# Four-layer gated cross-attention kernel: where the second shift, the last routed adds and the layer-one side work are placed

**Profiler page.** How to read it: one execution, slowest core, us unless ns; L and a number is a source line. 1 busy time by engine, 2 the same in 40 slices (tenths; PEclk the granted TensorE clock), 3 DMA queues, 4 the chain that set the end, 5 groups by cost and what they waited for, 6 DMA issues and landing times. The chain is left out here.

```text
span 748.5 us, 13940 instructions
## 1 busy us (share of the span) xinstructions
PE 663.1 (89%) x4446; PEld 455.1 (61%) x4446; DVE 529.6 (71%) x1617; ACT 350.4 (47%) x620; POOL 224.5 (30%) x315
## 2 busy tenths in 40 slices
PE   9998898898888887899789999976788989999997
PEld 4644476766764665487567778652233328777776
DVE  5686988879787788878875572757986967335545
ACT  2573456576455755142126326235488794122220
POOL 1000377812000122112315652632352220623430
PEclk9999999999999999999999999996799999999999
DMA  6997431050000230000071260012000053233315
GB/s 174 341 235 152 162 101 49 17 171 1 3 2 1 77 94 1 1 0 1 30 253 59 64 205 22 29 44 72 2 2 2 4 173 61 79 106 100 93 57 175
DMA packets 55565, 60.23 MB, mean 80 GB/s; under 512 B 13847, under 2 KB 48808, under 8 KB 55496
## 3 DMA queue, kind: packets, MB, share of 16 engines
q1 hardware_dynamic: 50408, 46.02, 21.8%
q0 software_dynamic: 4848, 13.28, 5.1%
q10 hardware_dynamic: 240, 0.05, 0.0%
HBM read 34.92 MB, written 24.20 MB: 79 GB/s over the span
## 5 line engine op out<-in xcount | busy, mean ns | idle before, releaser
L2068 ACT ACTIVATE arenas<-psum 128x512 f32<-128x512 f32 (+6 forms) x89 | 62.9, 733 | 47.9 <-PE psum L1215 40.0
L3356 DVE TENSOR_REDUCE arenas<-psum 128x2 f32<-128x512 f32 x96 | 61.8, 683 | 12.2 <-PE psum L1819 10.9
L1023 POOL TENSOR_SCALAR arenas<-arenas,small 128x1024 f32<-128x1024 f32 x8 | 9.0, 1124 | 151.3 <-DVE small L3047 151.3
L1040 POOL DMA_INDIRECT experts_l<-shared,small x30 | 29.5, 982 | 62.7 <-ACT shared L2381 51.7
L2068 ACT ACTIVATE late<-psum 128x512 f32<-128x512 f32 (+1 forms) x51 | 25.6, 503 | 43.1 <-PE psum L1215 43.0
L1215 PE MATMUL psum<-conb,shared 128*128 128x128 bf16 (+2 forms) x512 | 37.6, 229 | 7.2 <-issue 2.1
L1215 PEld LDWEIGHTS psum<-conb,shared 128*128 128x128 bf16 (+2 forms) x512 | 33.2, 118 | 14.6 <-issue 12.0
L1215 PE MATMUL psum<-con,early 128*128 128x128 f32 (+1 forms) x188 | 32.2, 282 | 10.7 <-ACT late L2068 5.1
L2428 ACT ACTIVATE early<-psum 128x1024 f32<-128x1024 f32 x32 | 32.0, 1031 | 17.1 <-PE psum L1836 16.7
L1703 PE MATMUL psum<-arenas,early 128*128 128x256 f32 x160 | 36.7, 383 | 1.1 <-DVE arenas L3510 1.1
L1703 PE MATMUL psum<-early,late 128*128 128x256 f32 x128 | 32.5, 403 | 5.4 <-DVE early L3249 5.3
(11 more groups left out here) (456 smaller groups left out, 1763.7 us busy)
## 6 DMA issues: line engine op xcount, KB each, us to landing
sorted_l<-late SPq DMA_DIRECT2D x3, 1920.0 KB, 17.4
early<-sorted_l SPq DMA_DIRECT2D x6, 645.0 KB, 5.8
early<-in_L_ffn_sw SPq DMA_DIRECT2D x3, 1024.0 KB, 9.7
late<-sorted_l SPq DMA_DIRECT2D x23, 129.0 KB, 2.1
sorted_l<-late SPq DMA_DIRECT2D x1, 2944.0 KB, 24.5
early<-in_L_ffn_We_gate_up SPq DMA_DIRECT2D x2, 1408.0 KB
early<-in_L_ffn_expert_w SPq DMA_DIRECT2D x2, 1024.0 KB, 6.8
early<-in_L_ffn_w SPq DMA_DIRECT2D x1, 2048.0 KB, 8.3
```

The lines of the kernel that those rows point to most:

```text
L1023: pool.tensor_scalar(ha[s][:, rows], ha[s][:, rows], c2[s][:, t:t + 1], ROUND, ALU.mult, ALU.add)
L1040: pool.indirect_dma_start(expert_rows2[p], bass.IndirectOffsetOnAxis(dest2[p][:, i:i + 1], 0), out_r2[k], None).then_inc(outs_sent[k], 16)
L2068: act.activation(dst, view(v), ACT.Copy, scale=scale).then_inc(f.drained(i, key), 1)
L3356: dve.tensor_reduce(nm, q3d(f.slot(0, ("max", w, k)), 2, S), X, ALU.max, negate=True)\
```

**Old kernel.**

| | before |
|---|---|
| median of 3 runs | 748.82 us (748.71 to 749.53) |
| profiled execution: its own time, its span | 750.36 us, 748.5 us |
| PE, PEld busy | 663.1 us (89%), 455.1 us (61%) |
| DVE, ACT, POOL busy | 529.6 us (71%), 350.4 us (47%), 224.5 us (30%) |
| layer-one feed-forward, 240 to 260 us: PE, DVE, ACT busy | 17.63, 14.62, 14.97 of 20 us |
| the same, 260 to 280 us | 15.30, 16.82, 11.47 of 20 us |
| attention front, 510 to 517 us: PE, DVE, ACT busy; granted clock | 3.93, 3.89, 5.70 of 7 us; 0.69 |
| 517 to 530 us | 10.70, 12.01, 4.56 of 13 us; 0.64 |
| 530 to 545 us | 11.36, 13.88, 8.15 of 15 us; 0.77 |
| 545 to 560 us | 13.09, 11.80, 12.94 of 15 us; 1.00 |
| 560 to 580 us | 17.30, 14.38, 17.72 of 20 us; 1.00 |

**Reference program.**

```python
def _L1_ffn_ref(x, w_gate, w_up, w_down):      # 8-bit activations, ternary weights
    gate = bitlinear(x, w_gate); up = bitlinear(x, w_up)     # (4, 256, 1024)
    intermediate = silu(gate) * up
    return h_bitlinear(intermediate, w_down)   # Walsh-Hadamard transform, quantise, matmul

def _L2_ffn_ref(x, ...):
    ...                                        # shared part, and 8 experts, top 2
    routed_out = jnp.einsum('ted,te->td', out_e, combine).reshape(b, s, d)
    return shared_out + routed_out

def _L3_xattn_ref(q, k, v):                    # 32 query heads on 8 key heads, width 8
    scores = jnp.einsum('bkgsd,bktd->bkgst', qh, kh) * scale
    attn = softmax(scores, axis=-1)
    return jnp.einsum('bkgst,bktd->bkgsd', attn, vh)...

x = x + tanh(g_xattn[1]) * _L1_xattn_ref(_layernorm(x), ctx, ...)
x = x + tanh(g_ffn[1])   * _L1_ffn_ref(_layernorm(x), ...)
...
x = x + tanh(g_ffn[2])   * _L2_ffn_ref(_layernorm(x), ...)
x = x + tanh(g_xattn[3]) * _L3_xattn_ref(_layernorm(x), ctx, ctx)
```

**Patch.** In the attention: TensorE turns unit 1's shift behind the first score tile of unit 0 and not ahead of it, and VectorE copies it inside unit 2. The routed adds of batch 2 begin at the sixth maximum of unit 2 and not at the second. The routed adds of batch 3 leave VectorE: GpSimd does them (one multiplication of 128 x 1024 elements and two additions of 128 x 512) behind batch 2's query parts, and VectorE normalises batch 3 beside the maxima of unit 4 and not of unit 3. In the layer-one feed-forward: VectorE takes one step of the second pair's work ahead of the tiles, then two at each half of tile 0, one and two at the halves of tile 1 (before: one at each half of tiles 0 to 3); the 25 places of the weight turns are bunched. A semaphore of one plan changes with it.

```diff
@@ plan
-                f = f or Fills(None if (stage, g) == ("l1x", "V") else sem(f"filled_{stage}{g}"))
+                f = f or Fills(None if g == "V" else sem(f"filled_{stage}{g}"))
@@ places of the weight turns in the layer-one feed-forward
-        beside_f1 = paced(6, (22, 1.5)) + [41, 45, 48]
+        beside_f1 = [6, 7, 8, 9, 10, 11, 15, 16, 17, 18, 22, 23, 24, 25, 26, 27, 31, 32, 33, 34, 35, 36, 40, 41, 44]
@@ GpSimd
+            def routed_back2(n):
+
+                v, x = back2[n // 2][:, n % 2], q3d(xs[:, n, :], T, D)
+                w = wsel[:, :, n * T:(n + 1) * T].rearrange("p k t -> p t k").unsqueeze(3).broadcast_to([P, T, 2, D])
+                pool.wait_ge(results_in2[n], 16)
+                pool.tensor_tensor(v, v, w, ALU.mult)
+                pool.drain()
+                for k in range(2):
+                    pool.tensor_tensor(x, x, v[:, :, k], ALU.add)
+                    pool.drain()
+                pool.drain().then_inc(added3_ready, 1)
...
             query_parts(2)
+            routed_back2(3)
             stack_turned(2)
             key_parts(3)
@@ TensorE: attention3_head, attention3
-                    shift3(w)
+                    if w == 0:
+                        shift3(w)
                     yield
...
                     exp3(w, m)
                     next(maxima, None)
+                    if g == 0:
+                        shift3(1)
@@ VectorE: ffn1
                 second = second_rows()
+                advance(second, 1)
                 yield from steps(2)
...
-                            next(second, None)
+                            if step == 0:
+                                advance(second, 2)
+                            elif step == 1:
+                                advance(second, 1 + h)
                             yield
@@ VectorE: attention3_head, attention3
                     shift_rows3(w)
                     yield from steps(2)
-                    shift_turned3(w)
+                    if w == 0:
+                        shift_turned3(w)
...
+            def normed_last():
+                dve.wait_ge(added3_ready, 1)
+                yield from norm_steps("l3x", [B - 1], xn3_rows(B - 1))
+
             def attention3():
                 for w in range(2, UNITS):
-                    beside = routed_back(1, [w], xn3_rows(w)) if w < 4 else steps(0)
+                    beside = routed_back(1, [w], xn3_rows(w)) if w == 2 else normed_last() if w == 4 else steps(0)
+                    first = 6 if w == 2 else 2
                     for k in range(16):
                         maximum3(w, k)
+                        if (w, k) == (2, 0):
+                            shift_turned3(1)
                         if k == SHIFT_AT and w > 2:
                             shift_turned3(w - 1)
                         if k == 2 and w >= 4:
                             reciprocals3(w - 4)
-                        if k >= 2:
+                        if k >= first:
                             next(beside, None)
                     alone(beside)
```

More of the change, by code:

```diff
@@ L466, in flamingo_gated @@
         x_done = sig("x_done")
-        rec_ready, x3_ready = sig("l3x_rec_ready"), sig("l3x_x_ready")
+        rec_ready, x3_ready, added3_ready = sig("l3x_rec_ready"), sig("l3x_x_ready"), sem("l3x_added_ready")
         setup_ready, picks_ready, index_ready, sent = (sem(n) for n in ("setup_ready", "picks_ready", "index_ready", "sent"))
```

**Effect.** About level: a run takes 0.49% less time than it did.

The kernel after takes 747.71 us (median of 20 runs, 745.69 to 751.54); 20 runs of the kernel before, taken with them, have a median of 750.90 us (747.93 to 757.42). The ratio is 0.9951, 95% interval 0.9933 to 0.9969: 0.49% or about 3.7 us faster (the medians differ by 3.2 us). The 748.82 us that stand above are three runs of the kernel before; with twenty its level is 2 us higher.

A forecast was written before the change was run, and what follows sets the result against it. VectorE was taken to bound the attention's front, with TensorE waiting on it; from 545 us TensorE and ScalarE are nearly full. 748.8 - 5 (attention) - 1 (feed-forward) = 742.8 us, 8 times in 10 between 738.8 and 747.4.

The forecast's parts named there:

- minus 5 us for the attention: Fourth layer's attention: 6 us counted from VectorE's relieved front, less about 1 us of waiting at the fourth batch's column turn.
- The attention front gets shorter: Start of the fourth layer's attention: about 9 us leave VectorE, of which 6 count because TensorE has its own work.
- What comes back is about 1 us: Attention: the fourth batch's query parts on GpSimd begin only behind the later normalisation, so its column turn waits about 1 us.
- GpSimd does the adds in its idle time in about 5 us: Attention: GpSimd's multiplication and two additions take 2.3 + 1.2 + 1.2 us, inside its idle 11.68 us.
- The adds leaving VectorE are a gain: Attention front: the fourth batch's adds (batch 3), 2.00 + 2.35 us beside a busy GpSimd, leave VectorE.
- The feed-forward gives 1 us: Layer-one feed-forward: second pair's statistics and roots fill waits of 2.74 and 3.17 us; bunched turns may use up part; minus 1.
- The strongest way to the other side: Late normalisation delays query parts, fourth columns and shifts by 6 us or more, bunched turns cost 2: 751 us; slower 0.10.

**Why the prediction was wrong.**

I forecast 742.8 us, 0.80% under the 748.82 us of before, from minus 5 us for the attention and minus 1 us for the feed-forward. Measured: 747.71 us, ratio 0.9951 (0.9933 to 0.9969), 3.7 us faster. The direction was right; the size was not, and its two terms were the wrong way round. The main cause of the gain is the layer-one feed-forward: with that part of the change alone the kernel took 0.9954 of before (0.9929 to 0.9980), with the attention part alone 1.0006 (0.9977 to 1.0035). The term that failed is the attention's: minus 5 us forecast, nothing measured, because the late normalisation cost 4.4 us and not 1.

- **The attention front gets shorter: right, at 4.2 to 5.3 us and not 6.** I said that the wait for the second shift (1.94 us), the wait for DMA (1.88 us) and batch 3's adds (4.35 us) leave the front, and that 6 us of it count. Counted from GpSimd's last gather in the feed-forward ahead of the attention, the third batch's last columns were turned after 33.3 us, against 37.6 us in the profile of before and 38.5 to 38.6 us in three others with the old attention. The shift is worth none of it: with it moved alone that turn stood at 38.6 us and the kernel took 1.0016 of before (0.9989 to 1.0042). With batch 2's adds later as well it stood at 35.8 and 37.0 us in two profiles; the rest came with batch 3's adds. The clock read 0.51 and 0.52 in two stretches of 5 us of this front, as it had read 0.50 before; the sum had no term for it.
- **What comes back is about 1 us: wrong, and this is the step that failed.** I saw that the fourth batch's query parts would start behind the late normalisation, and priced it as a 1 us wait. From the third batch's last column turn to the fourth batch's first it took 20.4 us against 15.9: 4.4 us came back, and the first turn came at 53.7 us against 53.5 us before. 2.00 us of that are TensorE idle for GpSimd, which waited 6.66 us for VectorE. The other 2.4 us are unit 4 itself, into which the normalisation moved: VectorE was busy 4.39 and 4.78 of 5 us there, and TensorE waited 2.2 us for its maxima, where it had waited 0.4. The sum had taken the next unit to have room; with 3.3 us of small operations put in, it had not. With the normalisation begun in unit 3 and ended in unit 4 the stretch took 18.5 us without any wait for GpSimd, with all of it in unit 3 15.9 us again. Behind the wait the clock read 0.50, and the attention ended at 110.6 us, against 109.5 us in the trace of before and 110.5 to 110.6 us in the three others. Putting the normalisation four maxima later made the kernel 3 to 4 us slower still (1.0004 of before, 0.9981 to 1.0028); putting GpSimd's adds into its earlier idle time, so that the normalisation fits in unit 3, brought 0.9914 (0.9886 to 0.9942).
- **GpSimd does the adds in its idle time in about 5 us: right.** They took 1.90 + 2.68 us.
- **The adds leaving VectorE are a gain: not shown.** With them back on VectorE and all else kept the kernel took 0.9944 of before (0.9913 to 0.9974), no slower than with them on GpSimd. They cost 3.1 us there, not the 4.35 counted, and what the front saved was paid behind.
- **The feed-forward gives 1 us: too small.** It gave about 3.5 us (0.9954), and the stage is shorter by about 3.5 us in the traces (median 138.0 us in eight profiles against 141.5 us in four). I counted VectorE's idle time that the early steps fill, and held the bunched weight turns for a cost. The early steps alone gave nothing measurable (1.0011, 0.9988 to 1.0035), the bunched turns alone lost (1.0026, 1.0005 to 1.0048), both together gained 0.46%. Bunching cuts TensorE's waits for ScalarE's copies from 5.1 us to 0.9, and alone it opens a wait of 5.1 us for the second pair's quantising; with that done early this wait is not there. The terms do not add.
- **The strongest way to the other side** was a late normalisation that holds up the columns by 6 us, and bunched turns that cost 2. The first mechanism was the true one, at about 4 us: enough to cancel the attention's gain. The second came true only for the turns bunched alone (0.26%, about 2 us).

That the direction came out right is luck in part: it was forecast mainly from the attention, which gave nothing, and came from a term that was counted at 1 us. The two errors, about 5 us too much and 2.5 us too little, partly cancelled.

The level matters too. The forecast started from three runs at 748.82 us, and twenty have a median of 750.90 us. Taken as fractions of 748.82 us the range ran from 0.9866 to 0.9981 and holds 0.9951; in microseconds its upper end, 747.4, is missed by 0.3. From the higher level my 0.80% would still be 744.9 us, 2.8 us under the measured time.

What stays open: how much the better placements of the normalisation are worth. Its begin in unit 3 with the adds left late shortened the attention by 2.7 us in the trace, but the timed ratio was 0.9955 (0.9929 to 0.9981), as with the kernel after. Why the early steps alone save nothing is told from TensorE's waits in one profile of each kernel, and is in part argued.

**What to carry to other kernels.**

When work moves to an idle engine, follow its result to the next reader in program order and price the work that moves with it: here the adds fitted into free GpSimd time, but the normalisation behind them landed late, in a unit with no room, ahead of a turn that TensorE cannot skip. The earlier idle gap of the same engine, with the consumer left where it was, was worth another 2 to 3 us. Two rearrangements that each look like a gain can need one another: try them together before dropping one that loses alone.

**What the runs showed of the hardware.**

VectorE's operations that read two SBUF operands and GpSimd's operations hold one another up: a pair of 128x256 adds on VectorE took 0.87 us alone and 2.60 and 2.14 us beside GpSimd's adds, while reductions from PSUM stayed at 0.69 us. So an add costs up to three times its busy time by where it stands, and the two pairs of adds that read 4.35 us in the kernel before were only 1.7 us of work. It goes both ways. In the layer-one feed-forward, with that part of the change alone, GpSimd's rounding met an addition of VectorE and took 1.58 us instead of 1.04, and VectorE's next addition then took 1.52 us instead of 0.68:

```profile
258.68 0.69 DVE L3038 TENSOR_TENSOR shared<-arenas 128x512 f32<-128x512 f32 x1
259.29 1.52 DVE L3039 TENSOR_TENSOR shared<-arenas 128x512 f32<-128x512 f32 x1
```

```profile
258.69 1.58 POOL L1028 TENSOR_SCALAR shared<-arenas 128x1024 bf16<-128x1024 f32 x1 [0.15 <-issue]
```

The granted clock can read 0.50 (1.2 of 2.4 GHz) with TensorE nearly full. In the kernel after with GpSimd's adds held back until maximum 9 of unit 2 and the normalisation in unit 3, by windows of 5 us (us, PE, PEld, DVE, ACT, POOL busy, granted clock, DMA share, GB/s):

```profile
520.00:525.00 5.00, 2.88 (x18) 0.61 (x10) 4.40 (x12) 1.02 (x1) 2.01 (x2) 0.72 0.00 0
525.00:530.00 5.00, 4.72 (x24) 1.38 (x24) 4.63 (x11) 2.63 (x3) 4.02 (x8) 0.50 0.01 2
530.00:535.00 5.00, 5.00 (x42) 2.10 (x39) 4.39 (x14) 3.01 (x4) 1.75 (x2) 0.75 0.03 7
```

TensorE was busy 2.88 of 5 us when the clock fell, with two waits for VectorE's maxima of 2.1 us together (the longer 1.65 us), and 4.72 of 5 us at the lower level. In a stretch where VectorE sets the pace a high busy share of TensorE can be the low clock, not more work. The Trainium skill, "TensorE: Matmul & The Clock Gate", section "A second HAM failure mode: psum-queue depth-cycling", tells of a clock that goes back and forth where the engine pauses briefly and often between groups of matmuls; the trace agrees with that: 0.50, 0.96, 0.72, 0.50, 0.75, 1.00 in the six windows from 510 to 540 us.
